# A graph-attention and expert layer: one input of VectorE's long products is read from PSUM instead of SBUF

## The chip, the core and the metric

One core of one Trainium2 chip. The metric is the device time of one execution in microseconds (us); the kernel before takes 2810.34 us, the median of three runs.

## The reference

`x` holds 6,250 nodes of 256 features, `src` and `dst` the 200,000 edges, sorted by `dst`. Cut to what matters here, the graph part (4 heads of 64):

```python
h = (layernorm(x) @ W).reshape(N, 4, 64)
alpha_s, alpha_d = sum(h * att_src), sum(h * att_dst)      # one number per node and head
e = leaky_relu(alpha_s[src] + alpha_d[dst], 0.2)           # src, dst with a self-loop per node
ex = exp(e - segment_max(e, dst)[dst])
out = segment_sum(h[src] * (ex / segment_sum(ex, dst)[dst]), dst) + bias
x = x + out
x = x + experts(layernorm(x))                              # two of six experts per node
```

## The kernel before

**Tiling.** The nodes make 49 windows of 128 (`NW`), with their sums in `acc` in SBUF: 260 columns a window, four heads of 64 features and one column for the sum of weights. The edges make 196 groups (`NG`) of 1,024, each of 8 tiles (`TILES`) of 128. A step (`STEPS`, 244 of them) is a group within one window: a group whose edges end in two windows is worked through in two steps. Later windows have fewer edges, so the steps per group rise towards the end of the loop.

**Before the loop** all nodes are normalised and projected; the rows with their scores go to `node_rows` in DRAM. The self-loops are done for all nodes at once: ScalarE takes the exponentials (L785) into SBUF (`ad_rest`), and VectorE copies them into the weight column of `acc` (L1348) and multiplies all 49 windows by them (L1349, 128x12544). SyncE meanwhile writes flags and step lists to DRAM and back.

**The gathers.** For each group GpSimd issues 8 indirect DMAs (L690), each of 128 rows of 260 numbers, by indices that lie in SBUF (`idx_tab`), into one of 4 slots (`SLOTS`). From the fifth group on it waits for `slot_free` first (L688). SyncE counts a slot free when the messages of the steps that used it are made, and counts a group `landed` when its rows are there (`relay`, L571 to 581). Behind the first four groups of its queue it issues the 18 loads of the experts' weights (L587 to 590).

**A step** runs over four engines, with its parts of neighbouring steps interleaved in each engine's order by hand (`pe_iter`, `dve_iter`, `act_iter`; a Fori over 6 steps at a time). In VectorE's order, for step `k`:

- the segmented maximum over the scores, as a scan (L1387) whose second input is the transposed scores in PSUM (bank 2)
- the first half of the next step's one-hot matrix (L1375): iota, a bf16 row in SBUF, compared with the edges' columns, 128x512 a half
- the sum of edge and node scores of step `k - 1` (L1395, from bank 5), the scan's result times its segment ends (L1399, from bank 3), the leaky ReLU and the subtraction (L1405, L1407)
- the second half of the one-hot, then the cap on the weights (L1414), which come from ScalarE's exponentials (L849) in the SBUF buffer `wexp`
- four weighings (`weigh`, L1420, 128x512 each): weight of an edge and head, spread over 64 features, times the gathered row. Between them stand the maximum over bank 4 (L1426) and the short instructions that raise the window's maximum (L1431, L1436, L1443, L1446)
- the sum into `acc` from bank 6 or 7 (L1455).

TensorE transposes the scan (L1051, bank 3) and the scores (L1091, bank 2), takes the maximum to the nodes (L1055, bank 4), transposes the one-hots (L1065, banks 0 and 1), looks the nodes' scores up (L1084, bank 5) and sums the messages (L1043, banks 6 and 7). ScalarE copies the transposed one-hots out (L852), scales `acc` (L845), copies the columns of a step (L803) and its scores (L816). The order is kept with counting semaphores; where a later instruction of the same engine reads what an earlier one wrote, it waits for that too.

**Behind the loop** follow normalisation, router, scatter into slots (L717), the experts' products over 59 tiles of 256 rows, and the picks (L725). L1666 adds the experts' bias there: PSUM first, SBUF second, 128x512.

## Time and profile before

| | us |
|---|---|
| median of three runs | 2810.34 |
| lowest and highest run | 2800.6 and 2813.37 |
| the profiled execution, its own time | 2807.04 |
| its span, first to last instruction | 2805.3 |
| busy: TensorE (PE) | 2134.1 (76%) |
| busy: VectorE (DVE) | 1704.9 (61%) |
| busy: ScalarE (ACT) | 976.0 (35%) |
| busy: GpSimd (POOL) | 1813.6 (65%) |
| mean granted TensorE clock | 0.877 of full |
| first gather of the loop starts at | 124.2 |
| last gather of the loop starts at | 2213.7 |

All rows further down come from that one execution. A row of a group names line, engine and operation, then what it writes and reads, the count, the busy time, the mean of one in nanoseconds and the engine's idle time just before, with what ended most of it. In a timeline the first number is the start from the span's beginning, the second the duration. A share of busy time is a mean over a loop and a tail that have different limits, so the stretches are read separately.

### The profile page before, as it was taken

What the parts mean: (1) busy time and instruction counts of PE and PEld (TensorE: products, weight loads), DVE (VectorE), ACT (ScalarE), POOL (GpSimd) and SP (SyncE); (2) the same over time, 40 slices, a digit from 0 to 9 for tenths busy, and PEclk for the clock granted to TensorE, in tenths of its full rate; (3) what the DMA queues carried; (4) which work ended last, traced back from release to release, by engine and by line L of the source; (5) the groups of instructions that cost most, each with busy time, mean ns of one, the idle gap of its engine ahead of it and who ended that gap; (6) DMA issues with size and microseconds to landing.
All of it is one profiled execution on the core that took longest, in us unless ns stands there. A gap on an engine that the chain in (4) does not pass through costs nothing.

```text
span 2805.3 us, 64221 instructions
## 1 busy us (share of the span) xinstructions
PE 2134.1 (76%) x16928; PEld 1626.8 (58%) x16929; DVE 1704.9 (61%) x5311; ACT 976.0 (35%) x3027; POOL 1813.6 (65%) x1794
## 2 busy tenths in 40 slices
PE   5457767777777787887888888888888755998990
PEld 4335555555555565655566656666666534887880
DVE  5535556556666666666676777777777764552353
ACT  3322223233333333333333333343434342543330
POOL 0267777777777777777777777777777443240255
PEclk9768888888988888998998999999999856999995
DMA  4653333333333333333333333333333333343354
GB/s 150 180 165 104 104 103 104 103 104 103 103 104 103 103 103 103 103 105 101 103 103 103 103 103 103 103 103 101 103 103 103 93 102 107 108 135 106 118 186 149
DMA packets 163328, 314.22 MB, mean 112 GB/s; under 512 B 41760, under 2 KB 89598, under 8 KB 163200
## 3 DMA queue, kind: packets, MB, share of 16 engines
q0 software_dynamic: 84960, 235.58, 30.7%
q1 hardware_dynamic: 66560, 73.55, 8.3%
q10 hardware_dynamic: 11712, 4.01, 0.5%
q8 instruction: 35, 0.57, 0.1%
q14 instruction: 61, 0.50, 0.1%
HBM read 264.41 MB, written 50.19 MB: 112 GB/s over the span
## 4 chain that ended last, share of the span: by engine, by line
POOL 59%; issue 18%; PE 12%; DMA 3%; DVE 3%; SPq 2%; ACT 1%; DVEq 0%; POOLq 0%; ACTq 0%
POOL arena L690 57%; PE bank L1163 6%; PE bank L1204 3%; POOL slot_rows L717 2%; DMA arena<-slot_rows 1%; PE bank L982 1%; POOL arena L725 1%; PE bank L1186 1%; PE bank L1122 1%; DMA arena<-expert_rows,arena 1%; DVE stats L1226 1%; SPq L589 0%; DMA node_rows<-acc 0%; DVE arena L1666 0%; SPq L557 0%
## 5 line engine op out<-in xcount | busy, mean ns | idle before, releaser
L690 POOL DMA_INDIRECT arena<-node_rows,column_data x1568 | 1606.4, 1024 | 570.8 <-issue 477.1
L1043 PE MATMUL bank<-arena 128*128 128x260 f32 x3904 | 1078.2, 425 | 0.8 <-DVE arena L1420 0.8
L1043 PEld LDWEIGHTS bank<-arena 128*128 128x128 f32 x3904 | 804.3, 215 | 209.0 <-DVE arena L1420 83.4
L1420 DVE SCALAR_TENSOR_TENSOR arena<-wexp,arena 128x512 f32<-128x512 f32 x976 | 666.9, 685 | 0.4 <-issue 0.4
L1387 DVE TENSOR_TENSOR_SCAN scan_ring<-flag_ring,bank 32x128 f32<-32x128 f32 x244 | 99.5, 408 | 580.6 <-PE bank L1091 578.8
L1375 DVE TENSOR_TENSOR arena<-iota_b,col_ring 128x512 f32<-128x512 bf16 x488 | 326.2, 669 | 15.3 <-ACT col_ring L803 15.3
L852 ACT ACTIVATE arena<-bank 128x1024 bf16<-128x1024 bf16 x244 | 249.7, 1023 | 217.6 <-PE bank L1065 217.6
L845 ACT ACTIVATE acc<-acc,keep x976 | 260.6, 338 | 176.5 <-DVE acc L1455 100.2
L816 ACT ACTIVATE score_ring<-arena 128x32 f32 x244 | 63.0, 258 | 724.1 <-SPq L580 633.2
L1065 PE MATMUL bank<-ident_b,arena 128*128 128x128 bf16 x1952 | 219.2, 244 | 84.6 <-DVE arena L1375 79.8
L1091 PE MATMUL bank<-ident,score_ring 128*32 128x128 f32 x244 | 70.1, 287 | 251.5 <-ACT score_ring L816 251.4
L717 POOL DMA_INDIRECT slot_rows<-arena x98 | 105.1, 1072 | 183.7 <-DVE arena L1554 155.6
L1163 PE MATMUL bank<-arena,column_data 128*128 128x256 f32 x944 | 218.6, 385 | 0.3 <-ACT arena L932 0.3
L725 POOL DMA_INDIRECT arena<-expert_rows,arena x98 | 93.7, 956 | 177.0 <-DMA expert_rows<-arena 83.1
L1084 PEld LDWEIGHTS bank<-parts,arena 128*128 128x128 bf16 x5856 | 183.2, 96 | 37.7 <-issue 1.0
L1065 PEld LDWEIGHTS bank<-ident_b,arena 128*128 128x128 bf16 x1952 | 127.8, 106 | 131.9 <-DVE arena L1375 101.9
L1163 PEld LDWEIGHTS bank<-arena,column_data 128*128 128x128 f32 x944 | 178.4, 194 | 23.4 <-DVE column_data L1628 0.7
L1084 PE MATMUL bank<-parts,arena 128*128 x5856 | 182.9, 166 | 0.8 <-issue 0.8
L1073 PE MATMUL bank<-ident_b 128*128 128x512 bf16 x488 | 181.3, 460 | 0.0
L1091 PEld LDWEIGHTS bank<-ident,score_ring 128*32 128x32 f32 x244 | 23.2, 95 | 262.3 <-ACT score_ring L816 262.2
L1055 PE MATMUL bank<-seg_ring,arena 128*128 128x4 bf16 x1952 | 87.1, 166 | 98.3 <-DVE seg_ring L1399 98.3
L1666 DVE TENSOR_TENSOR arena<-bank,eb 128x512 f32<-128x512 f32 x59 | 40.7, 691 | 170.7 <-PE bank L1204 166.9
(228 smaller groups left out, 2039.2 us busy)
## 6 DMA issues: line engine op xcount, KB each, us to landing
arena<-node_rows,column_data POOLq DMA_INDIRECT x1568
arena<-slot_rows SPq DMA_DIRECT2D x59, 256.0 KB, 2.8
expert_rows<-arena SPq DMA_DIRECT2D x59, 256.0 KB, 2.0
node_rows<-acc SPq DMA_DIRECT2D x7, 910.0 KB, 10.3
arena<-in_x SPq DMA_DIRECT2D x7, 768.0 KB, 4.8
column_data<-in_x SPq DMA_DIRECT2D x7, 768.0 KB, 5.0
out_dram<-acc SPq DMA_DIRECT2D x7, 768.0 KB
ew<-in_L_ffn_expert_w SPq DMA_DIRECT2D x18, 256.0 KB
```

The source lines that it names most:

```text
L690: pool.indirect_dma_start(raw(g % SLOTS)[:, j * ROW:(j + 1) * ROW], None, node_rows, bass.IndirectOffsetOnAxis(ap=idx_tab[:, g * TILES + j ...
L717: pool.indirect_dma_start(slot_rows, bass.IndirectOffsetOnAxis(ap=pos_int[:, (b * 2 + r) * BW + t:(b * 2 + r) * BW + t + 1], axis=0), yn[b ...
L725: pool.indirect_dma_start(picked[n % PICKS][:, r * DIM:(r + 1) * DIM], None, expert_rows[WAVE_OF[b]], bass.IndirectOffsetOnAxis(ap=picked_ ...
L845: last = act.activation(part, part, ACT.Copy, scale=keep[:, r * HEADS + h:r * HEADS + h + 1])
L852: act.activation(onehot_t(u + 1), bank[(u + 1) % 2][:, :].bitcast(bf16), ACT.Copy).then_inc(oht_set, 1)
L1043: last = pe.matmul(bank[6 + v % 2][:, 0:ROW], onehot32(v)[:, j * P:(j + 1) * P], weighted(v)[:, j * ROW:(j + 1) * ROW], start=(j == 0), st ...
L1065: last = pe.transpose(bank[(u + 1) % 2][:, :].bitcast(bf16)[:, j * P:(j + 1) * P], onehot(u + 1, j), ident_b[:, :])
L1073: pe.matmul(bank[6 + v % 2][:, 0:512], ident_b[:, :], ident_b[:, :].unsqueeze(1).to_broadcast([P, 4, P]), start=True, stop=True)
L1084: last = pe.matmul(bank[5][:, j * 8:j * 8 + 8], onehot_t(u)[:, j * P:(j + 1) * P], parts3[:, bass.ds(w * 24 + part * 8, 8)], start=(part = ...
L1163: last = pe.matmul(to_bank[:, m * TT:(m + 1) * TT], w[j % 2][:, kk * 256 + m * P:kk * 256 + (m + 1) * P], frm[j % 2][:, kk * TT:(kk + 1) * ...
L1375: dve.tensor_tensor(onehot32(u + 1)[:, part * half * P:(part + 1) * half * P].rearrange("p (j n) -> p j n", n=P), iota_b[:, :].unsqueeze(1 ...
L1420: dve.scalar_tensor_tensor(parts[:, q, 0:HEAD_DIM], weight[:, q, :].to_broadcast([P, 2 * HEADS, HEAD_DIM]), CAP, rows[:, q, 0:HEAD_DIM], A ...
```

## The change

Six edits. The exponentials of the self-loops go to columns 0 to 195 of bank 6 instead of SBUF, and both the copy and the product read them there. ScalarE copies iota once into bank 4, in f32, and VectorE waits for that before the loop; both halves of every one-hot read it there. The exponentials of a step go to columns 0 to 31 of bank 5, in one buffer where there were two, and the cap and the four weighings read them there. To leave banks 4 and 5 free, TensorE's product for the maximum (L1055) moves to columns 64 to 95 of bank 3, beside the transposed scan, and the lookup (L1084) to columns 256 to 319 of bank 2, beside the transposed scores; VectorE's readers follow. The SBUF buffer `wexp` goes.

```diff
--- before.py
+++ after.py
@@ -350,7 +350,6 @@
         zsum = sb("zsum", Q)
         zlr = sb("zlr", Q)
         zexp = sb("zexp", 2 * Q)
-        wexp = sb("wexp", 2 * Q)
         score_ring = sb("score_ring", 3 * Q)
         lists = sb("lists", 4 * LIST, i32, parts=1)
 
@@ -458,6 +457,8 @@
         bank = [ctx.enter_context(nc.psum_tensor(f"bank{i}", [P, 512], f32)) for i in range(8)]
 
 
+        iota_ps, wexp, self_ps = bank[4][:, 0:P], bank[5][:, 0:Q], bank[6][:, 0:NW * HEADS]
+        iota_set = sem("iota_set")
         gat_in, bounds_ready = sem("gat_in"), sem("bounds_ready")
         weights_in, xblk_in = sem("weights_in"), sems("xblk_in", 2)
         consts = sem("consts")
@@ -782,7 +783,7 @@
             p1_take(NW - 1)
 
             act.wait_ge(self_fall, 1)
-            act.activation(ad_rest[:, NW * HEADS:2 * NW * HEADS], ad_rest[:, 0:NW * HEADS], ACT.Exp).then_inc(self_weight, 1)
+            act.activation(self_ps, ad_rest[:, 0:NW * HEADS], ACT.Exp).then_inc(self_weight, 1)
 
             n = 0
             half = TILES // 2
@@ -794,6 +795,7 @@
                                        bank[4 + n % 2][:, :].rearrange("p (j s) -> p j s", j=half), ACT.Copy).then_inc(col_copied, 1)
                         n += 1
             act.wait_ge(col_copied, n)
+            act.activation(iota_ps, iota_b[:, :], ACT.Copy).then_inc(iota_set, 1)
             act.wait_ge(flags_out, 16 * CHUNKS * HEADS)
             act.wait_ge(windows_in, 16)
 
@@ -846,7 +848,7 @@
                     last.then_inc(scaled, 1)
                 if on(-1):
                     act.wait_ge(z_set, k)
-                    act.activation(wexp[:, (1 - r) * Q:(2 - r) * Q], zexp[:, (1 - r) * Q:(2 - r) * Q], ACT.Exp).then_inc(wexp_set, 1)
+                    act.activation(wexp, zexp[:, (1 - r) * Q:(2 - r) * Q], ACT.Exp).then_inc(wexp_set, 1)
                 if on(1):
                     act.wait_ge(oht_ps, k + 2)
                     act.activation(onehot_t(u + 1), bank[(u + 1) % 2][:, :].bitcast(bf16), ACT.Copy).then_inc(oht_set, 1)
@@ -1052,7 +1054,7 @@
                     w = pe.value_load(lists[0:1, bass.ds(it * UNROLL + u, 1)], min_val=0, max_val=NW - 1)
                     pe.wait_ge(seg_set, k + 1)
                     for j in range(TILES):
-                        last = pe.matmul(bank[4][:, j * HEADS:(j + 1) * HEADS], onehot(u, j),
+                        last = pe.matmul(bank[3][:, 64 + j * HEADS:64 + (j + 1) * HEADS], onehot(u, j),
                                          seg_ring[:, u % 2 * Q + j * HEADS:u % 2 * Q + (j + 1) * HEADS], start=True, stop=True)
                     last.then_inc(px_ps, 1)
                 if on(1):
@@ -1081,7 +1083,7 @@
                     pe.nop(nofuse=True)
                     for j in range(TILES):
                         for part in range(3):
-                            last = pe.matmul(bank[5][:, j * 8:j * 8 + 8], onehot_t(u)[:, j * P:(j + 1) * P],
+                            last = pe.matmul(bank[2][:, 256 + j * 8:256 + j * 8 + 8], onehot_t(u)[:, j * P:(j + 1) * P],
                                              parts3[:, bass.ds(w * 24 + part * 8, 8)],
                                              start=(part == 0), stop=(part == 2))
                     last.then_inc(ex_ps, 1)
@@ -1345,9 +1347,10 @@
             dve.wait_ge(self_weight, 1)
             dve.wait_ge(node_rows_out, 16 * NB)
             parts_all = acc[:, :].rearrange("p (r c) -> p r c", c=HC)
-            link(dve.tensor_copy(parts_all[:, :, HEAD_DIM:HC], ad_rest[:, NW * HEADS:2 * NW * HEADS].unsqueeze(2)))
+            link(dve.tensor_copy(parts_all[:, :, HEAD_DIM:HC], self_ps.unsqueeze(2)))
             link(dve.tensor_tensor(parts_all[:, :, 0:HEAD_DIM], parts_all[:, :, 0:HEAD_DIM],
-                                   parts_all[:, :, HEAD_DIM:HC].to_broadcast([P, NW * HEADS, HEAD_DIM]), ALU.mult))
+                                   self_ps.unsqueeze(2).to_broadcast([P, NW * HEADS, HEAD_DIM]), ALU.mult))
+            dve.wait_ge(iota_set, 1)
 
             dve.wait_ge(windows_in, 16)
             dve.wait_ge(col_copied, 4 * CHUNKS)
@@ -1364,7 +1367,7 @@
             def dve_iter(it, u, on):
                 k = it * UNROLL + u
                 r = u % 2
-                ex = bank[5][:, 0:8 * TILES].rearrange("p (j c) -> p j c", c=8)
+                ex = bank[2][:, 256:256 + 8 * TILES].rearrange("p (j c) -> p j c", c=8)
                 z = zexp[:, (1 - r) * Q:(2 - r) * Q]
                 half = TILES // 2
 
@@ -1373,7 +1376,7 @@
                         n = (u + 1) % UNROLL
                         cols = col_ring[:, n * 2 * TILES + part * half:n * 2 * TILES + (part + 1) * half]
                         dve.tensor_tensor(onehot32(u + 1)[:, part * half * P:(part + 1) * half * P].rearrange("p (j n) -> p j n", n=P),
-                                          iota_b[:, :].unsqueeze(1).to_broadcast([P, half, P]),
+                                          iota_ps.unsqueeze(1).to_broadcast([P, half, P]),
                                           cols.unsqueeze(2).to_broadcast([P, half, P]), ALU.is_equal).then_inc(onehot_set, 1)
 
                 if on(0):
@@ -1409,7 +1412,7 @@
                 one_hot(1)
                 if on(-1):
                     parts = weighted(u - 1).rearrange("p (r c) -> p r c", c=HC)
-                    weight = wexp[:, (1 - r) * Q:(2 - r) * Q].unsqueeze(2)
+                    weight = wexp.unsqueeze(2)
                     dve.wait_ge(wexp_set, k)
                     dve.tensor_single_scalar(parts[:, :, HEAD_DIM:HC], weight, CAP, ALU.min).then_inc(w_set, 1)
 
@@ -1423,7 +1426,7 @@
                 weigh(0)
                 if on(0):
                     dve.wait_ge(px_ps, k + 1)
-                    dve.tensor_reduce(top[:, :].unsqueeze(2), bank[4][:, 0:Q].rearrange("p (j h) -> p h j", h=HEADS), AX.X, ALU.max).then_inc(top_set, 1)
+                    dve.tensor_reduce(top[:, :].unsqueeze(2), bank[3][:, 64:64 + Q].rearrange("p (j h) -> p h j", h=HEADS), AX.X, ALU.max).then_inc(top_set, 1)
                 weigh(1)
                 if on(0):
                     dve.wait_ge(top_set, k + 1)
```

## Rows read from the trace of the kernel before

**Rows 1.** The page, part 4: chain that ended last, shares by engine.

```profile
POOL 59%; issue 18%; PE 12%; DMA 3%; DVE 3%; SPq 2%; ACT 1%; DVEq 0%; POOLq 0%; ACTq 0%
```

**Rows 2.** The page, part 5: costliest groups, busy us, mean ns | idle before.

```profile
L690 POOL DMA_INDIRECT arena<-node_rows,column_data x1568 | 1606.4, 1024 | 570.8 <-issue 477.1
...
L1420 DVE SCALAR_TENSOR_TENSOR arena<-wexp,arena 128x512 f32<-128x512 f32 x976 | 666.9, 685 | 0.4 <-issue 0.4
...
L1666 DVE TENSOR_TENSOR arena<-bank,eb 128x512 f32<-128x512 f32 x59 | 40.7, 691 | 170.7 <-PE bank L1204 166.9
```

**Rows 3.** View of line L690: least, middle and longest duration in ns; one wait.

```profile
L690 POOL DMA_INDIRECT arena<-node_rows,column_data x1568: 941/946/13761, 124.2 to 2213.7; - x196
...
  SPq L577: 7.0, 1
```

**Rows 4.** The waits, whole span: who waited for whom, us in total, times, longest.

```profile
DVE scan_ring L1387 <- PE bank L1091: 578.8, 243, 8.9
```

**Rows 5.** Timeline of one step, 2099.6 to 2101.7 us: start us, duration us, what.

```profile
2099.68 0.68 DVE L1420 SCALAR_TENSOR_TENSOR arena<-wexp,arena 128x512 f32<-128x512 f32 x1
...
2100.09 1.09 POOL L690 DMA_INDIRECT arena<-node_rows,column_data  x1 [0.30 <-issue]
...
2100.38 0.68 DVE L1420 SCALAR_TENSOR_TENSOR arena<-wexp,arena 128x512 f32<-128x512 f32 x1
...
2101.05 0.68 DVE L1420 SCALAR_TENSOR_TENSOR arena<-wexp,arena 128x512 f32<-128x512 f32 x1
...
2101.48 1.07 POOL L690 DMA_INDIRECT arena<-node_rows,column_data  x1 [0.30 <-issue]
2101.65 0.15 DVE L1436 SCALAR_TENSOR_TENSOR top_l<-top_e 128x4 bf16<-128x4 f32 x1
```

**Rows 6.** Timeline, 859.6 to 860.1 us: a gather that starts during the scan.

```profile
859.66 0.41 DVE L1387 TENSOR_TENSOR_SCAN scan_ring<-flag_ring,bank 32x128 f32<-32x128 f32 x1 [4.35 <-PE bank L1091]
...
859.85 1.63 POOL L690 DMA_INDIRECT arena<-node_rows,column_data  x1 [0.30 <-issue]
860.00 0.65 DVE L1375 TENSOR_TENSOR arena<-iota_b,col_ring 128x512 f32<-128x512 bf16 x1
```

**Rows 7.** Timeline at 2117.1 and 2657.6 us: gathers beside VectorE instructions that read PSUM.

```profile
2117.15 0.43 DVE L1455 TENSOR_TENSOR acc<-acc,bank 128x260 f32 x1 [0.29 <-issue]
2117.20 0.94 POOL L690 DMA_INDIRECT arena<-node_rows,column_data  x1 [0.30 <-issue]
...
2657.63 0.69 DVE L1666 TENSOR_TENSOR arena<-bank,eb 128x512 f32<-128x512 f32 x1 [1.71 <-PE bank L1204]
...
2657.77 0.95 POOL L725 DMA_INDIRECT arena<-expert_rows,arena  x1 [0.30 <-issue]
```

**Rows 8.** Timeline of the loop's beginning, 123.9 to 195.4 us; SPq is SyncE's queue.

```profile
123.93 13.22 DVE L1349 TENSOR_TENSOR acc<-acc 128x12544 f32<-128x12544 f32 x1
124.21 13.76 POOL L690 DMA_INDIRECT arena<-node_rows,column_data  x1 [86.74 <-DMA node_rows<-acc]
...
167.24 0.69 DVE L1420 SCALAR_TENSOR_TENSOR arena<-wexp,arena 128x512 f32<-128x512 f32 x1
...
177.38 0.95 POOL L690 DMA_INDIRECT arena<-node_rows,column_data  x1 [0.30 <-issue]
...
180.35 13.94 SPq L589 DMA_DIRECT2D ew<-in_L_ffn_expert_w  x18
...
195.41 0.94 POOL L690 DMA_INDIRECT arena<-node_rows,column_data  x1 [7.04 <-SPq L577]
```

**Rows 9.** Timeline: VectorE's scans at the head of steps 220, 226, 227 and 240.

```profile
2054.80 0.41 DVE L1387 TENSOR_TENSOR_SCAN scan_ring<-flag_ring,bank 32x128 f32<-32x128 f32 x1 [1.80 <-PE bank L1091]
...
2097.54 0.41 DVE L1387 TENSOR_TENSOR_SCAN scan_ring<-flag_ring,bank 32x128 f32<-32x128 f32 x1 [0.74 <-PE bank L1091]
...
2104.15 0.41 DVE L1387 TENSOR_TENSOR_SCAN scan_ring<-flag_ring,bank 32x128 f32<-32x128 f32 x1 [0.72 <-PE bank L1091]
...
2196.43 0.41 DVE L1387 TENSOR_TENSOR_SCAN scan_ring<-flag_ring,bank 32x128 f32<-32x128 f32 x1 [2.48 <-PE bank L1091]
```

## The prediction

> **What bounds the kernel now.** I read the chain of waits first: the gathers of L690 on GpSimd hold more than half of the span, and the time between them ("issue") most of the rest [rows 1]. Next, the view of that line: 1,568 gathers, least 941 ns, middle one 946, mean 1,024, and a gap of 477.1 / 1,566 = 0.305 us before each; they ran one behind another from 124.2 to 2213.7 us and waited for a free slot only once [rows 2, 3]. So the aggregation runs at GpSimd's pace. The waits agree: VectorE waits at the head of a step, 578.8 us over 243 steps, 2.4 us each [rows 4]. What I asked then was why the mean is 78 ns above the middle value: 1606.4 - 1,568 x 0.946 = 123.1 us of gathers that lasted too long.
>
> The timeline answers it. A gather that starts 0.41 us into a weighing (L1420, both inputs in SBUF) lasts 1.09 us, and ends 0.82 us after the weighing does: 2099.68 + 0.68 = 2100.36, 2100.09 + 1.09 = 2101.18. The next pair repeats it: the weighing ends at 2101.73, the gather at 2102.55 [rows 5]. The first gather of all starts during the self-loop product (L1349, 13.22 us, both inputs in SBUF) and lasts 13.76 us: the product ends at 137.15, the gather at 137.97, 0.82 us later again [rows 8]. So a gather needs something that a VectorE instruction with two SBUF inputs holds to its end. One whose second input is in PSUM doesn't hold it: 0.05 us into L1455 (0.43 us) a gather lasts 0.94. Nor does one with PSUM in the first place and SBUF in the second, the order that the changed lines will have: 0.14 us into L1666 (0.69 us, left to run 0.55) a gather lasts 0.95, where a holder would have made it 1.37 [rows 7].
>
> The Trainium skill (SBUF — State Buffer, Who interferes with whom) says that a VectorE instruction with two SBUF inputs contends with a GpSimd instruction that reads SBUF and that one with at most one such input does not; the rows agree, 1.09 and 1.07 us against 0.95. The same section also reasons, marked there as inferred, that `tensor_tensor` should leave the making of descriptors alone; by that the change would bring nothing, and 13.76 us speaks against it.
>
> **The change, part by part.**
> *Self-loop product.* Its second input is in PSUM, so the first gather takes 0.95 instead of 13.76 us. Its own 13.2 us stay and end before the first step, as before. What is late next is SyncE's queue. It hands out slots and, behind its first four groups, issues 18 weight loads in 13.94 us; it begins them 2.97 us after the start of gather 31 (177.38 to 180.35), and gather 40 starts 1.12 us after their end (194.29 to 195.41) [rows 8]. New: gather 31 starts at 124.21 + 31 x 1.251 = 162.98 and would let SyncE go on at 165.95, but the slot released there needs the first step's last weighing, which ends at 167.24 + 0.69 = 167.93 and does not move. The loads then end at 181.9 and gather 40 starts at about 183.1: **-12.3 us**. The wait of 7.0 us changes place and size (some 4 us at gather 32, 5 at gather 40) and is inside this.
>
> *One-hots and weighings.* From gather 40 to the last there are 1,527 intervals in 2213.7 - 195.4 = 2018.3 us. Undisturbed, one is 0.946 + 0.305 = 1.251 us: 1909.8. **-108.5 us** [rows 3, 8].
>
> *What stays.* Five short instructions of 128x4 and 128x32 elements (L1405, L1431, L1436, L1443, L1446) still have both inputs in SBUF. They last 0.15 to 0.2 us, and since the first 0.125 us after a gather's start cost nothing (0.946 - 0.82), one can add 0.07 us at most. Bounds: 0, and 244 steps x 5 x 0.03; I take **+1**. That they take hold ahead of time is a rival below.
>
> *VectorE's step.* Six long instructions and the cap of L1414 read PSUM. Nearest row: 128x512 f32 from PSUM and SBUF, mean 691 ns, against 685 for L1420; the one-hot now takes 650 to 690 [rows 2, 6]. So 7 x 6 to 7 x 20 ns a step; below nothing is open too, since L1666 has no predecessor that it could overlap. I take +0.07. A step that waits for nothing now takes 2104.15 - 2097.54 = 6.61 us, so 6.68 [rows 9]. Late in the loop steps come densest: 20 of them in 2196.43 - 2054.80 = 141.6, 7.08 each [rows 9]; with gathers at 1.251 for the 1.32 of now they come every 6.70. It still fits, with nothing to spare; where three windows in a row need a step of their own, it won't: **+1.5 us** at the end. The cover of now, 7.08 - 6.61 = 0.47 us a step, is used up there by the faster gathers.
> A page says more: the Trainium skill (VectorE: DVE Perf Modes, The TRN2 errata) gives a PSUM source a fixed 120 cycles where an SBUF source has 58. The rows have 6 ns for the same shape. By the page seven instructions would add 0.45 us, the densest stretch would be bound by steps, and the sum some 10 us higher, an estimate from that page.
>
> *ScalarE.* It writes the 128x32 weights into PSUM in place of SBUF, and iota (128x128) once. The first is needed only after the one-hot's second half, of 0.65 us; I put it at nothing. One weight buffer instead of two adds no wait: the exponentials wait for the scores (L1407), which VectorE computes after the last weighing of the step before. If the cover went, 0.1 us a step, still under the slack except in the last fifth. The iota is written before the first step, in a stretch in which the first flags are still on their way: nothing.
>
> *Shared banks.* The maximum's product (L1055) joins the transposed scan in bank 3, the lookup (L1084) the transposed scores in bank 2. Each write follows a read of the same bank that it already waited for, so no order changes: 0.
>
> *The tail* (591.6 us behind the last gather) is not touched: 0.
>
> **Sum:** -12.3 - 108.5 + 1 + 1.5 = -118.3 us. The profiled execution took 2807.0 us, which gives 2688.7; the median of the runs is 3.3 above it, so **2692 us**.
>
> **Rivals.**
> A. *Short instructions take hold early.* A gather that starts 0.19 us into the scan L1387 (whose second input is in PSUM) lasts 1.63 us, to 0.83 us behind the one-hot that follows the scan, though that starts only 0.15 us later [rows 6]. So the hold can be taken while the instruction in front still runs. With weighings that hold nothing, L1431 and L1436, queued behind the second and third, could hold from 0.12 us into them to their own end. For: that row. Against: both wait for a semaphore first, L1431 also stands behind a nop, and today the gather in the third weighing ends 0.82 us after that weighing, not after L1436 [rows 5]. Price: over 0.56 us of start times a delay falling from 0.50 to 0, so 0.126 / 1.251 = 0.10 us each, two of them in 244 steps: 49 us. Time 2741. Chance 0.17.
> B. *VectorE becomes the bound late in the loop.* PSUM operands that cost 60 to 150 ns more, not 6, give steps of 7.0 to 7.7 us. For: no row has a PSUM input read with a stride of zero over 512 elements. Against: L1666's 691 ns. At 7.1 the last 24 steps lose 0.4 us each, at 7.6 the later half of the loop is bound by steps: 2702 to 2735. Chance 0.07.
> C. *It does not do what it says*: what counts is SBUF in the second place, whatever the first is. Then nothing moves but +0.07 us hidden a step: 2810. For: one gather in the tail that overlapped L1666 was long. Against: the row at 2657.77 [rows 7] and its like. Chance 0.04.
> D. *Slower.* A repeated PSUM element is read at half rate, so each of the six long instructions takes 0.53 us more and the step 6.61 + 3.2 = 9.8 us. The first 40 steps come at about 10 us a group anyway and reach 550; the other 204 would be bound by VectorE, 550 + 204 x 9.8 = 2549 against 2214 for the last gather now, so 2810 + 335 = 3145. It decides from steps of (2214 - 550) / 204 = 8.2 us on, 0.26 us more for each of the six. Nothing in the trace speaks for it. Chance 0.04.
>
> **Numbers.** The forecast itself has 0.68. Its own range is 2680 (all of 123 us, no tight steps, the lower runs) to 2706. The range asked for goes up to A and B with the larger costs: 2677 to 2745. A measurement of this kernel can't tell 0.5%, 14 us, from no change. Faster: forecast, A and B, 0.92; within: C, 0.04; slower: D, 0.04.
>
> **What would show it.** Right: L690's mean falls from 1,024 to about 0.95 us with no value over 1.1, the first at 0.95; its last start moves from 2213.7 to near 2095; L1375 and L1420 last 0.66 to 0.70; VectorE's wait at the head of a step shrinks from 2.4 us to some 2. A shows as gathers of 1.1 to 1.4 us that start in the second and third weighings and end 0.82 us behind L1431 and L1436. B shows as GpSimd waiting for SyncE many times. If gathers in one-hots still last 1.3 us, C. If L1349 no longer covers the first gather but gather 40 stays at 195, SyncE's queue was misread.

## The result, and the profile after

| | before | after |
|---|---|---|
| median (lowest to highest), us | 2808.03 (2800.6 to 2813.37), 4 runs | 2698.8 (2695.95 to 2702.54), 4 runs |
| ratio, 95% interval | | 0.9614 (0.9587 to 0.9640) |
| profiled execution, its span | 2807.04, 2805.3 | 2700.43, 2698.7 |
| forecast | | 2692, range 2677 to 2745 |

The change takes 109 us off, 3.9%. Line numbers shift by 1 to 3: L690 is now L691, L1375 L1378, L1387 L1390, L1420 L1423, L1349 L1351.

The page after, part 4 (the chain), which answers to [rows 1]:

```profile
PE 11%; DVE 3%; DMA 3%; POOL 2%; issue 1%; SPq 1%; ACT 1%; DVEq 0%; POOLq 0%; ACTq 0%
```

These shares sum to about a fifth of the span. The step back from the last instruction was followed only into the tail this time, so this row no longer tells what bounds the loop; the next views have to. Part 5 of the same page, to be read against [rows 2]:

```profile
L691 POOL DMA_INDIRECT arena<-node_rows,column_data x1568 | 1486.9, 948 | 576.3 <-issue 476.0
...
L1423 DVE SCALAR_TENSOR_TENSOR arena<-bank,arena 128x512 f32<-128x512 f32 x976 | 664.8, 685 | 0.4 <-issue 0.4
...
L1378 DVE TENSOR_TENSOR arena<-bank,col_ring 128x512 f32<-128x512 f32 x488 | 326.0, 668 | 16.1 <-ACT col_ring L805 16.1
```

The gathers' mean fell from 1,024 to 948 ns, 1606.4 - 1486.9 = 119.5 us of GpSimd's time. The weighings stay at 685 ns and the one-hots at 668, although one input of each is now in PSUM. The view of the gathers' line, against [rows 3], and the waits, against [rows 4]:

```profile
L691 POOL DMA_INDIRECT arena<-node_rows,column_data x1568: 942/949/963, 123.9 to 2099.5; - x196
...
  issue: 476.0, 1561
...
  SPq L578: 13.6, 6
```

```profile
DVE scan_ring L1390 <- PE bank L1093: 459.3, 232, 5.2
```

The longest of 1,568 gathers lasts 963 ns; before it was 13,761. Waits for a slot have gone from one to six (two near the start, three late, and one no longer than the usual 0.3 us), and VectorE waits 459.3 us at the heads of steps, not 578.8. One step of the timeline, in the columns of [rows 5]:

```profile
1828.76 0.41 DVE L1390 TENSOR_TENSOR_SCAN scan_ring<-flag_ring,bank 32x128 f32<-32x128 f32 x1 [0.72 <-PE bank L1093]
1828.96 0.94 POOL L691 DMA_INDIRECT arena<-node_rows,column_data  x1 [0.30 <-issue]
...
1832.27 0.68 DVE L1423 SCALAR_TENSOR_TENSOR arena<-bank,arena 128x512 f32<-128x512 f32 x1
...
1832.71 0.95 POOL L691 DMA_INDIRECT arena<-node_rows,column_data  x1 [0.30 <-issue]
1832.87 0.15 DVE L1439 SCALAR_TENSOR_TENSOR top_l<-top_e 128x4 bf16<-128x4 f32 x1
...
1833.62 0.69 DVE L1423 SCALAR_TENSOR_TENSOR arena<-bank,arena 128x512 f32<-128x512 f32 x1
...
1833.97 0.95 POOL L691 DMA_INDIRECT arena<-node_rows,column_data  x1 [0.30 <-issue]
```

Three gathers start where some were held before: 0.20 us into the scan, 0.44 us into the third weighing, 0.35 us into the fourth. All last 0.94 or 0.95 us. The short L1439 with both inputs in SBUF stands right behind the third weighing and does no harm.

### The profile page after: what moved, and what is told of

It is laid out like the page before. It is cut to its first block and busy times, and to the rows that moved or that the text cites. A ratio compares the mean times of both kernels' runs of the same rounds, so it can differ in the third digit from the quotient of the medians.

```text
span 2698.7 us, 64223 instructions
## 1 busy us (share of the span) xinstructions
PE 2090.3 (77%) x16928; PEld 1594.7 (59%) x16929; DVE 1701.2 (63%) x5311; ACT 970.7 (36%) x3028; POOL 1694.6 (63%) x1794
## 5 line engine op out<-in xcount | busy, mean ns | idle before, releaser
L691 POOL DMA_INDIRECT arena<-node_rows,column_data x1568 | 1486.9, 948 | 576.3 <-issue 476.0
L1045 PE MATMUL bank<-arena 128*128 128x260 f32 x3904 | 1054.8, 418 | 1.0 <-DVE arena L1423 1.0
L1045 PEld LDWEIGHTS bank<-arena 128*128 128x128 f32 x3904 | 780.4, 209 | 202.2 <-DVE arena L1423 84.8
L1423 DVE SCALAR_TENSOR_TENSOR arena<-bank,arena 128x512 f32<-128x512 f32 x976 | 664.8, 685 | 0.4 <-issue 0.4
L1390 DVE TENSOR_TENSOR_SCAN scan_ring<-flag_ring,bank 32x128 f32<-32x128 f32 x244 | 99.5, 408 | 475.7 <-PE bank L1093 459.3
L1378 DVE TENSOR_TENSOR arena<-bank,col_ring 128x512 f32<-128x512 f32 x488 | 326.0, 668 | 16.1 <-ACT col_ring L805 16.1
L854 ACT ACTIVATE arena<-bank 128x1024 bf16<-128x1024 bf16 x244 | 249.9, 1024 | 220.8 <-PE bank L1067 220.8
L1067 PE MATMUL bank<-ident_b,arena 128*128 128x128 bf16 x1952 | 210.9, 237 | 88.5 <-DVE arena L1378 84.7
L726 POOL DMA_INDIRECT arena<-expert_rows,arena x98 | 93.6, 956 | 179.7 <-DMA expert_rows<-arena 83.3
L1086 PE MATMUL bank<-parts,arena 128*128 x5856 | 183.0, 166 | 0.8 <-issue 0.8
L1075 PE MATMUL bank<-ident_b 128*128 128x512 bf16 x488 | 169.9, 434 | 0.0
L934 ACT ACTIVATE arena<-bank,eb 128x256 f32<-128x256 f32 x236 | 98.8, 470 | 122.7 <-PE bank L1165 122.6
```

The source lines that it names most:

```text
L691: pool.indirect_dma_start(raw(g % SLOTS)[:, j * ROW:(j + 1) * ROW], None, node_rows, bass.IndirectOffsetOnAxis(ap=idx_tab[:, g * TILES + j ...
L726: pool.indirect_dma_start(picked[n % PICKS][:, r * DIM:(r + 1) * DIM], None, expert_rows[WAVE_OF[b]], bass.IndirectOffsetOnAxis(ap=picked_ ...
L854: act.activation(onehot_t(u + 1), bank[(u + 1) % 2][:, :].bitcast(bf16), ACT.Copy).then_inc(oht_set, 1)
L1045: last = pe.matmul(bank[6 + v % 2][:, 0:ROW], onehot32(v)[:, j * P:(j + 1) * P], weighted(v)[:, j * ROW:(j + 1) * ROW], start=(j == 0), st ...
L1067: last = pe.transpose(bank[(u + 1) % 2][:, :].bitcast(bf16)[:, j * P:(j + 1) * P], onehot(u + 1, j), ident_b[:, :])
L1075: pe.matmul(bank[6 + v % 2][:, 0:512], ident_b[:, :], ident_b[:, :].unsqueeze(1).to_broadcast([P, 4, P]), start=True, stop=True)
```

## Where the time went

The loop's beginning after, against [rows 8]:

```profile
123.74 13.22 DVE L1351 TENSOR_TENSOR acc<-acc,bank 128x12544 f32<-128x12544 f32 x1
123.87 0.95 POOL L691 DMA_INDIRECT arena<-node_rows,column_data  x1 [86.73 <-DMA node_rows<-acc]
...
168.77 0.95 POOL L691 DMA_INDIRECT arena<-node_rows,column_data  x1 [5.08 <-SPq L578]
...
182.28 0.95 POOL L691 DMA_INDIRECT arena<-node_rows,column_data  x1 [3.78 <-SPq L578]
...
168.73 12.42 SPq L590 DMA_DIRECT2D ew<-in_L_ffn_expert_w  x18
```

The end of the loop after: three late waits for a slot, the last gather, and the last addition into `acc`. Behind it the same addition before:

```profile
2027.19 0.95 POOL L691 DMA_INDIRECT arena<-node_rows,column_data  x1 [0.48 <-SPq L578]
...
2048.80 0.95 POOL L691 DMA_INDIRECT arena<-node_rows,column_data  x1 [1.86 <-SPq L578]
...
2070.65 0.95 POOL L691 DMA_INDIRECT arena<-node_rows,column_data  x1 [2.12 <-SPq L578]
...
2099.48 0.94 POOL L691 DMA_INDIRECT arena<-node_rows,column_data  x1 [0.30 <-issue]
...
2124.04 0.43 DVE L1458 TENSOR_TENSOR acc<-acc,bank 128x260 f32 x1 [1.89 <-PE bank L1045]
```

```profile
2233.95 0.42 DVE L1455 TENSOR_TENSOR acc<-acc,bank 128x260 f32 x1 [1.87 <-PE bank L1043]
```

| stretch | before | after | difference | forecast |
|---|---|---|---|---|
| up to gather 40 | 195.4 | 182.3 | -13.1 | -12.3 |
| gather 40 to the last | 2018.3 | 1917.2 | -101.1 | -108.5, and +1 for short holds |
| last gather to the end of the last addition | 20.7 | 25.0 | +4.3 | +1.5 |
| from there to the end of the span | 570.9 | 574.2 | +3.3 | 0 |
| sum | 2805.3 | 2698.7 | -106.6 | -118.3 |

## The experiments

Each is timed beside the kernel before, on the same chip; the ratio is against that. "Excess" is the busy time of the gathers' line above 1,568 x 945 ns = 1482 us, the level of all the kernels below in which no gather is held (1482.2 to 1482.5 us).

**One-hots from SBUF again.**

```diff
-    iota_ps.unsqueeze(1).to_broadcast([P, half, P]),
+    iota_b[:, :].unsqueeze(1).to_broadcast([P, half, P]),
```

> The changed kernel with the one-hots' iota read from SBUF again; weights and self-loop product stay in PSUM. If a gather is held by every VectorE instruction with two SBUF inputs: gathers that start in the one-hots, or in the scan more than 0.12 us after its start, last up to 1.4 and 1.7 us again; those in the weighings stay at 0.95. In the trace of before 47 of the 110 us of excess in the loop began there, so the excess in the line of the gathers comes back to 35 to 95 us and the time to 2730 to 2785. If the weighings alone were the trouble (four of the six long instructions): no excess, 2699.

Measured: 2731.5 us, ratio 0.9731 (0.9715 to 0.9747). The page's row of the gathers, and two of them in the timeline, one in a weighing and one in the scan:

```profile
L691 POOL DMA_INDIRECT arena<-node_rows,column_data x1568 | 1529.2, 975 | 572.0 <-issue 476.7
```

```profile
309.00 0.68 DVE L1423 SCALAR_TENSOR_TENSOR arena<-bank,arena 128x512 f32<-128x512 f32 x1
...
309.45 0.95 POOL L691 DMA_INDIRECT arena<-node_rows,column_data  x1 [0.30 <-issue]
...
843.80 0.41 DVE L1390 TENSOR_TENSOR_SCAN scan_ring<-flag_ring,bank 32x128 f32<-32x128 f32 x1 [1.09 <-PE bank L1093]
844.05 1.57 POOL L691 DMA_INDIRECT arena<-node_rows,column_data  x1 [0.30 <-issue]
844.14 0.65 DVE L1378 TENSOR_TENSOR arena<-iota_b,col_ring 128x512 f32<-128x512 bf16 x1
```

Excess 1529.2 - 1482.3 = 46.9 us, and it sits where the theory puts it: 0.45 us into a weighing 0.95 us, 0.25 us into the scan 1.57 us, up to 0.83 us behind the one-hot's end (844.79). The time rises by only 32.7 us over the changed kernel's: with slower gathers the late waits for a slot are gone (3.6 us), the last addition ends 18.6 us behind the start of the last gather and not 25.0, and the undisturbed gathers were 4.6 us shorter in all than in the trace after.

This edit takes iota back from f32 to bf16 too, so for the one-hots the place and the type were not varied apart. In the next two runs all operands are f32 as in the changed kernel, and only the place changes.

**Weights from SBUF again.**

```diff
+    wexp_sb = sb("wexp_sb", Q)
-    iota_ps, wexp, self_ps = bank[4][:, 0:P], bank[5][:, 0:Q], bank[6][:, 0:NW * HEADS]
+    iota_ps, wexp, self_ps = bank[4][:, 0:P], wexp_sb[:, :], bank[6][:, 0:NW * HEADS]
```

> The changed kernel with the exponentials (one buffer) in SBUF again, so that the cap and the weighings read SBUF; the one-hots stay with PSUM. If the hold is the cause: gathers in the weighings last 1.0 to 1.4 us again, those in scan and one-hots 0.95; 64 of the 110 us began in weighings, so an excess of 50 to 110 us and 2750 to 2800. Excess of this and of the one-hots' kernel need not add up to 110 us, since a held gather shifts the phase of the next. If one-hots alone were the trouble: 2699. If the single weight buffer costs a wait, it shows here too, as idle time of ScalarE before its exponentials.

Measured: 2768.7 us, ratio 0.9864 (0.9844 to 0.9885). The page's row and a gather 0.43 us into a weighing:

```profile
L692 POOL DMA_INDIRECT arena<-node_rows,column_data x1568 | 1564.2, 998 | 573.7 <-issue 476.8
```

```profile
311.00 0.69 DVE L1424 SCALAR_TENSOR_TENSOR arena<-wexp_sb,arena 128x512 f32<-128x512 f32 x1
...
311.43 1.07 POOL L692 DMA_INDIRECT arena<-node_rows,column_data  x1 [0.30 <-issue]
```

Excess 81.9 us. Either half of the edit gives back part of the gain, and each part in its own instructions. With the 12.8 us of the first gather the three make 142 us, more than the 124.1 that the kernel before had: a held gather moves all that follow, and so changes which of them meet the next long instruction.

**Self-loop product from SBUF again.** (The expectation's L1352 is the end of the statement at L1351.)

```diff
-    self_ps.unsqueeze(2).to_broadcast([P, NW * HEADS, HEAD_DIM]), ALU.mult))
+    parts_all[:, :, HEAD_DIM:HC].to_broadcast([P, NW * HEADS, HEAD_DIM]), ALU.mult))
```

> The changed kernel with the second input of the self-loop product in SBUF again (L1352). Hold: the first gather lasts 13.8 us, gather 31 starts 12.8 us later, at 175.5, the weight loads begin near 178.5 instead of 168, gather 40 starts near 193 instead of 182.3, and the time is 10 to 11 us longer, 2709. If the start is hidden by other waits of the loop (the steps are late at its end anyway): within 3 us of 2699.

Measured: 2703.4 us, ratio 0.9631 (0.9618 to 0.9644). The view of the gathers' line and gather 40:

```profile
L691 POOL DMA_INDIRECT arena<-node_rows,column_data x1568: 942/946/13927, 124.0 to 2102.8; - x196
```

```profile
192.52 0.94 POOL L691 DMA_INDIRECT arena<-node_rows,column_data  x1 [5.82 <-SPq L578]
```

The first gather and gather 40, 10.2 us later than after the change, are as expected. Against the changed kernel the medians differ by 4.6 us and the intervals of the ratios overlap, so the whole price of 10 us is seen in the trace's start but not proved in the time; against the kernels with 12 steps in the body or a short instruction more (2692 to 2693 us, below) it is 10 to 11.

**Only the two products moved to shared banks.**

```diff
 the kernel before, with
-    last = pe.matmul(bank[4][:, j * HEADS:(j + 1) * HEADS], onehot(u, j),
+    last = pe.matmul(bank[3][:, 64 + j * HEADS:64 + (j + 1) * HEADS], onehot(u, j),
-    last = pe.matmul(bank[5][:, j * 8:j * 8 + 8], onehot_t(u)[:, j * P:(j + 1) * P],
+    last = pe.matmul(bank[2][:, 256 + j * 8:256 + j * 8 + 8], onehot_t(u)[:, j * P:(j + 1) * P],
 ... (and VectorE's two readers follow)
```

> The kernel before with nothing but the two products moved to banks 3 and 2; all of VectorE's inputs as before. I put the shared banks at nothing: 2808, within 3 us, gathers with a mean of 1,024 ns as before. If sharing a bank makes a write wait for a read, a step that waits for nothing takes over 6.61 us, and with GpSimd as the bound even that would hardly show in the time; if sharing had any part in the gain, the time falls by over 5 us.

Measured: 2805.2 us, ratio 0.9997 (0.9986 to 1.0008). Its gathers' row:

```profile
L690 POOL DMA_INDIRECT arena<-node_rows,column_data x1568 | 1607.0, 1025 | 569.7 <-issue 477.1
```

Sharing the banks costs nothing and gives nothing.

**Half the gathers, before and after.** From the fifth group on only 4 of 8 tiles are gathered; the rest of a slot keeps older rows.

```diff
-    for j in range(TILES):
+    for j in range(TILES if g < SLOTS else TILES // 2):
-    sp.wait_ge(rows_in[u], it * (16 * TILES) + 16 * TILES)
+    sp.wait_ge(rows_in[u], it * (16 * TILES // 2) + 16 * TILES)
```

> The kernel before with only the first 4 of 8 tiles gathered from the fifth group on (the other half of a slot keeps older rows, so the sums are of other edges). GpSimd needs 5.0 to 5.3 us a group, so the steps set the pace and the scans' distance is the pace of a step that waits for nothing. My forecast took 6.61 us. The trace after shows a longer pace of about 7.1, 7.5 and 7.3 us in three of every six steps, at the end of the loop body of six. If that is so: a mean of 6.95 to 7.15 us over steps 20 to 240, and a loop that ends near 1880 us. If 6.61 holds: a mean of 6.6 to 6.7.

> The changed kernel, again with 4 of 8 tiles gathered from the fifth group on. Beside the same cut of the kernel before it gives what PSUM operands and shared banks cost a step, with GpSimd out of the way. I forecast +0.07 us a step; the trace after shows L1378 and L1423 at 668 and 685 ns as before, so now 0: a mean within 0.03 us of the other. By a fixed 62 cycles more for each of seven instructions it would be +0.45 us a step, and the loop 100 us longer.

Measured: 2474.0 and 2460.4 us, one run each. The scans of steps 20 and 240, first with the kernel before, then with the changed one (there also steps 120 to 123):

```profile
309.18 0.41 DVE L1387 TENSOR_TENSOR_SCAN scan_ring<-flag_ring,bank 32x128 f32<-32x128 f32 x1 [1.10 <-PE bank L1091]
...
1867.23 0.41 DVE L1387 TENSOR_TENSOR_SCAN scan_ring<-flag_ring,bank 32x128 f32<-32x128 f32 x1 [0.70 <-PE bank L1091]
```

```profile
296.41 0.41 DVE L1390 TENSOR_TENSOR_SCAN scan_ring<-flag_ring,bank 32x128 f32<-32x128 f32 x1 [1.11 <-PE bank L1093]
...
1007.52 0.41 DVE L1390 TENSOR_TENSOR_SCAN scan_ring<-flag_ring,bank 32x128 f32<-32x128 f32 x1 [1.23 <-PE bank L1093]
...
1015.00 0.41 DVE L1390 TENSOR_TENSOR_SCAN scan_ring<-flag_ring,bank 32x128 f32<-32x128 f32 x1 [1.11 <-PE bank L1093]
...
1022.32 0.41 DVE L1390 TENSOR_TENSOR_SCAN scan_ring<-flag_ring,bank 32x128 f32<-32x128 f32 x1 [1.09 <-PE bank L1093]
...
1028.93 0.41 DVE L1390 TENSOR_TENSOR_SCAN scan_ring<-flag_ring,bank 32x128 f32<-32x128 f32 x1 [0.72 <-PE bank L1093]
...
1855.15 0.41 DVE L1390 TENSOR_TENSOR_SCAN scan_ring<-flag_ring,bank 32x128 f32<-32x128 f32 x1 [0.71 <-PE bank L1093]
```

The pace is (1867.23 - 309.18) / 220 = 7.082 us a step before and (1855.15 - 296.41) / 220 = 7.085 after. So seven instructions that read PSUM, and the shared banks, cost 0.003 us a step; my +0.07 was too much. By the fixed 62 cycles more that the Trainium skill gives a PSUM source (VectorE: DVE Perf Modes, The TRN2 errata) the step would have grown by 0.45 us, an estimate from that page; no run here shows such a price. The pace itself is 7.08, not the 6.61 that I took from one pair of scans: 1007.52 to 1015.00 to 1022.32 to 1028.93 are steps of 7.5, 7.3 and 6.6 us. The difference in the time, 14 us, lies at the beginning: 12.8 of it are there by step 20, from the first gather.

What makes a step slow can be read from the same trace, with the changed kernel, around 1013 to 1015 us, the end of step 120:

```profile
1013.47 0.43 DVE L1458 TENSOR_TENSOR acc<-acc,bank 128x260 f32 x1 [0.29 <-issue]
...
1013.74 0.27 PE L1093 MATMUL bank<-ident,score_ring 128*32 128x128 f32 x1
```

The view of line L1362 from 1012.5 to 1015.05 us:

```profile
L1362 DVEq TENSOR_LOAD <-lists x2: 299/302/304, 1012.6 to 1013.6; - x2
```

At the head of every step VectorE's sequencer (DVEq in the rows, where waits, registers and jumps are handled) reads two numbers from `lists` in SBUF into registers: the step's window (L1362) and its slot (L1365). In steps 0 and 1 of each body of six it reads a third one between the last weighing and the addition, the window of two steps before (`window_of` where `u < 2`; the other steps find it in `wreg`). One such read takes 0.70 us: that of the next step's window goes from 1013.49 to the start of the slot's at 1014.20. The transposed scores are there at 1014.01, but the scan starts only at 1015.00, once the reads are through; the view still names TensorE. Over steps 20 to 238 the next scan starts 0.11 to 0.14 us behind the transposed scores (middle values) where steps 2, 3 and 4 of the body end, and 0.6 to 1.0 us behind them where steps 0, 1 and 5 end (the loop's jump is in step 5). The mean lengths by place in the body, 0 to 5, are 7.55, 7.51, 7.15, 6.63, 6.61 and 7.10 us. So the reads explain the slow steps 0 and 1. That is read from the trace; no run leaves the third read out, and why step 2 takes up to 8.3 us is open.

**Twelve steps in the loop's body.**

```diff
-UNROLL = 6
+UNROLL = 12
```

> The changed kernel with 12 steps in the loop body instead of 6, so half as many loop ends. If the slow steps stand at the loop's ends and make the steps late in its last part: the slots' waits near the end (3 of 0.5 to 2.1 us) go, the last addition comes 3 to 7 us sooner, 2693 to 2696. If they come from the rows' arrival or from the windows: no change, 2699.

> The changed kernel with 12 steps in the loop body and 4 of 8 tiles gathered from the fifth group on. If the loop's end costs 2 us or more: the mean distance of scans falls by 0.15 to 0.25 us against the same cut with 6 steps in the body. If the slow steps are spread by something else: same.

Measured: 2692.0 us, ratio 0.9595 (0.9576 to 0.9614), and with half the gathers 2496.4 us. The scans of steps 20 and 240 with half the gathers:

```profile
293.72 0.41 DVE L1390 TENSOR_TENSOR_SCAN scan_ring<-flag_ring,bank 32x128 f32<-32x128 f32 x1 [0.71 <-PE bank L1093]
...
1893.42 0.41 DVE L1390 TENSOR_TENSOR_SCAN scan_ring<-flag_ring,bank 32x128 f32<-32x128 f32 x1 [0.71 <-PE bank L1093]
```

(1893.42 - 293.72) / 220 = 7.271 us a step, 0.19 more than with 6 in the body. My theory, that half as many loop ends save half of what they cost, fell. The trace shows why: the loop's jump itself got dear. The view of line L745 (the Fori) on VectorE from 931 to 935 us, and the scan behind it:

```profile
L745 DVEq COMPARE_BRANCH  x1: 56/56/56, 931.5 to 931.5; - x1
L745 DVEq FUSED_REGOPS  x1: 74/74/74, 934.3 to 934.3; - x1
```

```profile
935.95 0.41 DVE L1390 TENSOR_TENSOR_SCAN scan_ring<-flag_ring,bank 32x128 f32<-32x128 f32 x1 [3.72 <-issue]
```

From the end of the jump to the sequencer's next instruction there are 2.77 us (mean of 16 jumps), with six steps in the body 0.25 (36 jumps). The 16 jumps take 44 us and the 35 or so of the shorter body 9, which makes 35 of the 1599.7 - 1558.7 = 41 us by which the 220 steps got longer. What half as many third reads should have saved does not show: steps 2 and 8 of the body of twelve take 7.8 and 7.6 us on the mean, and why is open. At the same time the page's two queues of instructions carry 244 + 47 packets where they carried 55 + 35 with six. So the longer body seems to be fetched anew at each jump; the wait is measured, the fetch as its reason is an inference. The full kernel's median is 7 us below the changed one's, but its interval overlaps, and its trace has gathers of 945 ns against 948, 4.4 us in all; I count that as no difference. Its three late waits for a slot have gone, and one of 4.2 us at gather 1440 has come.

**A short instruction behind the first weighing**, without and with a nop in front.

```diff
 behind weigh(0)
+    dve.tensor_tensor(idle_sum[:, :], ident[:, 0:HEADS], ident[:, HEADS:2 * HEADS], ALU.add)
```

> The changed kernel with one more instruction in every step: an addition of 128x4 from SBUF and SBUF right behind the first weighing, with no wait and no nop in front; its result is read by nobody. If a hold is taken when the instruction is issued, ahead of its turn: gathers that start 0.12 to 0.5 us into the first weighing last 1.1 to 1.5 us, an excess of 20 to 40 us in all, 2715 to 2735. If a short instruction holds only while it runs: no gather over 1.02 us, and 2699 to 2702 with 0.1 us more a step.

> The same with a nop between the first weighing and the short addition, as L1434 has one. In the trace after, L1434 and L1439 behind the second and third weighing held nothing. If the nop is what keeps the hold from being taken ahead: no gather over 1.02 us, 2699 to 2703. If it makes no difference: as without it.

Measured: 2693.3 us, ratio 0.9606 (0.9580 to 0.9632), and 2692.3 us, 0.9603 (0.9577 to 0.9628). A gather 0.31 us into the first weighing, with the added instruction (L1429) behind it, of the kernel without the nop:

```profile
347.73 0.68 DVE L1424 SCALAR_TENSOR_TENSOR arena<-bank,arena 128x512 f32<-128x512 f32 x1
...
348.04 0.95 POOL L692 DMA_INDIRECT arena<-node_rows,column_data  x1 [0.30 <-issue]
...
348.33 0.15 DVE L1429 TENSOR_TENSOR idle_sum<-ident 128x4 f32<-128x4 f32 x1
```

No gather is held, with a nop or without. The short instruction behind a weighing does not take hold while the weighing runs, so the nop was not what protected L1434. This tells of short ones alone: none of 4 columns was seen to hold a gather by itself, and a long one behind a weighing from PSUM was not tried. The 0.1 us a step cost nothing either.

**A short instruction ahead of the scan**, one-hots from SBUF.

```diff
 dve.wait_ge(score_ps, k + 1)
+    dve.tensor_single_scalar(idle_sum[:, :], ident[:, 0:HEADS], 1.0, ALU.add)
```

> The kernel with the one-hots from SBUF, and one instruction more in each step: a short addition of a constant to 128x4 numbers of SBUF, right before the scan and behind the same wait, so that the scan no longer comes first after VectorE's idle time. With the one-hots from SBUF a gather that starts 0.16 us or more into the scan waits for the end of the one-hot behind it, though that starts only 0.34 us after the scan. Theory 1, the next instruction takes hold when the scan's 128 columns have been read: the same offsets, 0.12 to 0.16 us into the scan, some 18 us of excess from gathers in the scan, 2731 to 2735. Theory 2, it is because the scan ends an idle time in which the queue behind it has filled up: gathers in the scan are held only from 0.3 us on, the excess from them falls under 6 us, and the time to 2715 to 2725.

Measured: 2738.0 us, ratio 0.9751 (0.9735 to 0.9767). A gather 0.15 us into the scan:

```profile
439.15 0.40 DVE L1392 TENSOR_TENSOR_SCAN scan_ring<-flag_ring,bank 32x128 f32<-32x128 f32 x1
439.30 1.66 POOL L692 DMA_INDIRECT arena<-node_rows,column_data  x1 [0.30 <-issue]
439.48 0.65 DVE L1379 TENSOR_TENSOR arena<-iota_b,col_ring 128x512 f32<-128x512 bf16 x1
```

It is held although the scan no longer ends an idle time: 0.83 us behind the end of the one-hot again. In this trace every one of the 32 gathers that start 0.12 us or more into the scan is held; between 0.07 and 0.10 us some are and some are not, in the run with the one-hots alone between 0.10 and 0.16. The second theory fell. The first fits this and the run before it (behind a scan of 128 columns the next takes hold after 0.07 to 0.16 us, behind a weighing of 512 not within 0.5), but the number of columns read was not varied by itself, and the shift from one run to the other is not explained.

**Weight loads spread, twelve steps.**

```diff
-UNROLL = 6
+UNROLL = 12
-    for w, d in ((ew1, e_w1), (ew2, e_w2), (ew3, e_w3)):
+    for it in (1, 2):
+        for u in range(SLOTS):
+            relay(it, u)
+            for w, d, e in loads[3 * (SLOTS * (it - 1) + u):3 * (SLOTS * (it - 1) + u) + 3]:
 ... (the load itself; the loop over the other groups starts at 3 and not at 1)
```

> A try to beat the changed kernel: 12 steps in the loop body, and SyncE's 18 weight loads three at a time behind the groups 5 to 10 instead of all behind the fourth. Theory: the wait of 3.8 us before gather 40 goes, and half of what the loop's ends cost: 2690 to 2694. If SyncE's queue is late again at a later group, or the loads now meet the gathers' own traffic: no better than with 12 steps alone.

Measured: 2690.1 us, ratio 0.9592 (0.9570 to 0.9613). Gather 40 starts at 179.7 and its wait is gone; one of 2.4 us at gather 1440 has come. It is the lowest median, 0.2% below the changed kernel by the ratios, with intervals that overlap: at most a small gain.

## Why the prediction was right, and where it was off

**The bound and its cause** were right. GpSimd's pace set the loop, and what made gathers longer was VectorE holding something while both inputs came from SBUF. The two undo runs show it instruction by instruction.

The step of the argument that called VectorE's 2.4 us at the head of a step a sign of slack was too generous: even the fastest steps show 0.72 there, and in those 0.72 us VectorE's sequencer is at its own register reads.

**The self-loop product**: -13.1 us to gather 40, forecast -12.3. SyncE's queue was late next, as said: waits of 5.1 and 3.8 us at gathers 32 and 40, forecast 4 and 5. That the size fits so well is in part luck (and the prediction's own terms, 181.9 + 1.12, add up to 183.0 and -12.4): the weight loads began at 168.73 and not at 167.9, and took 12.42 us where they had taken 13.94.

**One-hots and weighings**: 7.4 us less than the 108.5 of the sum. Half is that each gather of this execution lasts 948.3 ns on the mean, where the sum had 946: 1,527 x 2.3 ns = 3.5 us. No other trace has it (middle value 949 here, 946 in each of the others), but the changed kernel was traced only once, so whether it belongs to this execution or to its chip stays open. The other half, 3.6 us, are the three late waits for a slot.

**VectorE's step** is the term that I mis-sized, though its price for PSUM was even too high. I took 6.61 us for a step that waits for nothing; the runs with half the gathers give 7.08 before and after, mostly because steps 0 and 1 of each body of six read a third register and the jump stands in step 5. Late in the loop the faster gathers offer a step every 6.70 us, so the steps fell behind: 3.6 us of slot waits and 4.3 us more behind the last gather, 8 us where I had 1.5. I had read one pair of scans, and those of two fast steps; 20 of the same Fori would have shown that some steps take 7.1 to 8.3 us. A part of that slowness may have been hidden by the wait for rows.

**Short instructions** (+1, picked between bounds of 0 and 37 without a row that spoke for it) cost nothing that shows, and rival A, their hold ahead of time, is out by the trace after and by the two runs with one more. **Rival B** is out: 0.003 us a step. **Rival C** is out, a PSUM input in the first place frees the gathers as one in the second does. **Rival D** needed 0.26 us more for each long instruction and is out with B. **ScalarE and the shared banks** at nothing: right, by the run with the banks alone and by the unchanged pace.

**The tail**: +3.3 us in this execution, in work that the change does not touch. TensorE's busy time there is 410.2 us against 409.1, at a granted clock of 0.83 against 0.84; not looked into further.

**The total.** Against the forecast the four stretches are off by -0.8, +6.4, +2.8 and +3.3 us, so the gain of this execution is 11.7 us short of the 118.3, that of the medians 9.1. Three of the four misses have the same sign; the sum did not come out by their cancelling.

## What to carry to other kernels

Where GpSimd issues indirect DMAs without a pause, compare the mean of one with the middle value: the difference times the count is what neighbours cost it. If the long ones end a fixed time after a VectorE instruction, look at where that one's inputs lie; moving one of the two to PSUM freed GpSimd here at no cost to VectorE, and the place (first or second input) did not matter. Before you take such a gain in full, measure the pace of the next bound by itself, here by halving the gathers: it was 7% slower than the one undisturbed step that I had read. Read the steps by their place in the loop's body: a register read more, or the jump back, costs some of them time that no busy row shows. And before you unroll further, measure the jump.

## What the runs showed of the hardware

A gather that meets a hold ends 0.82 us after it, whatever is left of the hold (0.81 to 0.86 in over 400 gathers in weighings before), against 0.945 us undisturbed: the first 0.125 us are free.

The hold of an instruction can begin before its displayed start. Behind the scan it is there from 0.07 to 0.16 us into it on, some 0.2 us ahead of the one-hot's start; behind a weighing it is not there at 0.5 us, though only short instructions stood there. The Trainium skill (SBUF — State Buffer, Terms) calls the port pair locked for the full instruction. The traces agree (1.57 us in the run with one-hots from SBUF) and add that the displayed start of an instruction is not the start of its hold.

Reading one number from SBUF into a register takes VectorE's sequencer 0.70 us, of which 0.30 are the load.

The jump at the end of a body of 12 of these steps keeps VectorE's sequencer from its next instruction for 2.77 us, that of a body of 6 for 0.25; ScalarE's takes 2.4 against 0.19. With half the gathers, where nothing else bounds the loop, a step takes 7.27 against 7.08 us (one run each).
